# Demodulation rows of a conditioned attention kernel: products with a repeated column, exp(-log/2) on ScalarE, and a new split of the first batch's key work

### Which function is being tuned?

```python
style  = s @ aff_w.T + aff_b                                   # per batch, 256 values
w_mod  = w[None] * style[:, None, :]
demod  = rsqrt(sum(w_mod * w_mod, axis=2) + 1e-8)              # per batch, one per output feature
kx     = einsum('bni,boi->bno', x, w_mod * demod[:, :, None]) + b
# q = k = v = kx, 16 heads of 16; at each token the heads attend to each other:
A      = softmax(einsum('bnhd,bnjd->bnhj', q, k) / 4)
out    = einsum('bnhj,bnjd->bnhd', A, v)
x      = x + modulated_linear(out, ...)                        # second style, demod, weights
# adapter: w_down = down * (cond @ down_gamma) + cond @ down_beta, the same for up
x      = x + x + relu(x @ w_down) @ w_up
```

### Which lines change?

The demodulation row of batches 0 and 1 is computed on all partitions at once, from a product of the repeated column of squared styles with the squared weights; the reciprocal root becomes Ln, then Exp with scale -0.5, on ScalarE, and the ScalarE table is chosen by hand. The first bias goes from ScalarE to VectorE. In batch 0 all queries are made by VectorE and the fourth group of keys is copied by GpSimd. The output demodulation and the condition rows are computed later, and on ScalarE the condition rows stand ahead of the first exponentials.

```diff
 # TensorE
-            def demodulation_sums(ko):
...
-            def first_row(e):
...
+            def key_row_sums(e):
+
+                pe.wait_ge(style_sq_ready, 1)
+                pe.wait_ge(w_sq_ready, 1)
+                for k in range(KC):
+                    last = nc.tensor.matmul(ps_att[:, e, 0:F], style_sq[:, 0, k, e:e + 1].to_broadcast([P, P]),
+                                            w_sq[:, 0, k, :], start=(k == 0), stop=(k == KC - 1))
+                last.then_inc(key_row_sums_mm, 1)
+
+            def condition_rows():
+
+                pe.wait_ge(adapter_in_sb, 16)
+                pe.wait_ge(style_sq_ready, 2)
+                pe.wait_ge(w_sq_ready, 2)
+                for k in range(KC):
+                    nc.tensor.matmul(ps_adapter[0:B, 1, DM_K:DM_K + F], style_sq[:, 0, k, :], w_sq[:, 0, k, :],
+                                     start=(k == 0), stop=(k == KC - 1))
+                nc.tensor.matmul(ps_adapter[0:B, 1, DG:DG + 2 * HID], condT, cond_w[:, 0:2 * HID],
+                                 start=True, stop=True).then_inc(cond_mm, 1)
+                nc.tensor.matmul(ps_adapter[0:B, 0, :], condT, cond_w[:, 2 * HID:COND_COLS],
+                                 start=True, stop=True).then_inc(cond_mm, 1)
+
+            def output_demodulation_sums():
+
                 for m in range(KC):
                     for k in range(KC):
-                        last = nc.tensor.matmul(ps_adapter[:, ko, m * B:(m + 1) * B], w_sq[:, ko, k, m * P:(m + 1) * P],
-                                                style_sq[:, ko, k, :], start=(k == 0), stop=(k == KC - 1))
+                        last = nc.tensor.matmul(ps_att[:, 0, m * B:(m + 1) * B], w_sq[:, 1, k, m * P:(m + 1) * P],
+                                                style_sq[:, 1, k, :], start=(k == 0), stop=(k == KC - 1))
                 last.then_inc(demod_mm, 1)
...
             styles(0)
             keep_clock(P)
-            demodulation_sums(0)
+            key_row_sums(0)
+            key_row_sums(1)
             styles(1)
-            keep_clock(P)
-            pe.wait_ge(ident_ready, 1)
-            first_row(0)
-            demodulation_sums(1)
             keep_clock(2 * P)
             project(0, 0)
             project(0, 1)
-            first_row(1)
             condition_rows()
+            output_demodulation_sums()
 # ScalarE
-            nc.scalar.activation(warm_table[:, :], eps_bias[:, 0:1], ACT.Sqrt)
+            nc.scalar.preload_act_table_set("natural_log_exp_and_others")
+            nc.scalar.activation(warm_table[:, :], eps_bias[:, 0:1], ACT.Ln)
...
+            def key_row(e):
+
+                act.wait_ge(key_row_sums_mm, e + 1)
+                nc.scalar.activation(ps_att[:, e, F:2 * F], ps_att[:, e, 0:F], ACT.Ln,
+                                     bias=eps_bias[:, 0:1]).then_inc(log_ready, 1)
+                act.wait_ge(log_ready, e + 1)
+                nc.scalar.activation(ps_att[:, e, F:2 * F], ps_att[:, e, F:2 * F], ACT.Exp,
+                                     scale=-0.5).then_inc(key_row_ready, 1)
...
             squares(0)
             act.dma_start(adapter_sb[:, :], adapter_in).then_inc(adapter_in_sb, 16)
-            demodulation_root(0)
+            key_row(0)
+            key_row(1)
             squares(1)
-            seed_bias(0)
-            demodulation_root(1)
-            nc.scalar.activation(warm_table[:, :], eps_bias[:, 0:1], ACT.Exp)
+            output_weights(0)
             act.wait_ge(adapter_in_sb, 16)
             residual_input(0)
-            output_weights(0)
             act.wait_ge(masks_ready, 1)
             act.wait_ge(keys_zero, 1)
             spread_keys(0, 0)
             spread_keys(0, 1)
             seed_bias(1)
+            condition_rows()
             exponentials(0, 0)
-            condition_rows()
+            output_demodulation()
             exponentials(0, 1)
 # GpSimd
-            place_queries(0, 0)
-            place_queries(0, 1)
+            first_key_copy(0)
+            first_key_copy(1)
 # VectorE
             styles(0)
             masks()
-            styles(1)
-            demodulation(0)
+            first_bias()
             dve.wait_ge(wk_in, 16)
             key_weights(0)
-            demodulation(1)
+            styles(1)
             for b in range(NB):
                 keys(0, b)
-                second_queries(b)
-                last_key_copies(0, b)
+                queries(b)
             values(0)
             key_weights(1)
             softmax_shift(0, 0)
```

More of the change, by code:

```diff
@@ L96, in build @@
         style_sq = sb("style_sq", 2, KC, B)
-        demod = sb("demod", 2, KC, B)
+        demod = sb("demod", KC, B)
         eps_bias = sb("eps_bias", 1)
@@ L164, in build @@
         style_sq_ready = sem("style_sq_ready")
-        root_ready = sem("root_ready")
+        log_ready = sem("log_ready")
         demod_ready = sem("demod_ready")
-        first_rows_mm = sem("first_rows_mm")
+        key_row_sums_mm = sem("key_row_sums_mm")
+        key_row_ready = sem("key_row_ready")
+        rows_log = sem("rows_log")
         rows_ready = sem("rows_ready")
@@ L182, in build @@
         key_k_ready = sem("key_k_ready")
-        dve_key_k_ready = sem("dve_key_k_ready")
-        dve_key_q_ready = sem("dve_key_q_ready")
+        last_key_ready = sem("last_key_ready")
         val_ready = sem("val_ready")
@@ L257, in _ @@
             place_values(0)
-            sp.wait_ge(rows_ready, 2)
+            sp.wait_ge(rows_ready, 3)
             sp.dma_start(rows_dram, rows[0:B, :]).then_inc(rows_stored, 16)
@@ L298, in keep_clock @@
                 nc.tensor.matmul(ps_scores_flat[:, 0:n], filler[:, 0:P], filler[:, 0:n], start=True, stop=True)
-            def demodulation_sums(ko):
-                pe.wait_ge(style_sq_ready, ko + 1)
-                pe.wait_ge(w_sq_ready, ko + 1)
+            def key_row_sums(e):
[5 more added lines that the diff above has]
+                last.then_inc(key_row_sums_mm, 1)
@@ L347, in scores @@
                     if not isinstance(e, Batch):
-                        pe.wait_ge(dve_key_k_ready, after(e, 2, b + 1))
-                    if not isinstance(e, Batch) and e == 0:
-                        pe.wait_ge(dve_key_q_ready, b + 1)
+                        pe.wait_ge(last_key_ready, after(e, 2, b + 1))
                     if e >= 1:
@@ L502, in step @@
                 scores(e + 1)
+            pe.wait_ge(ident_ready, 1)
             scores(0)
@@ L546, in condition_rows @@
             def condition_rows():
                 act.wait_ge(cond_mm, 1)
+                nc.scalar.activation(rows[0:B, 0:F], ps_adapter[0:B, 1, DM_K:DM_K + F], ACT.Ln,
+                                     bias=eps_bias[0:B, 0:1]).then_inc(rows_log, 1)
+                nc.scalar.activation(rows[0:B, DG:UG], ps_adapter[0:B, 1, DG:UG], ACT.Copy).then_inc(rows_ready, 1)
+                act.wait_ge(rows_log, 1)
+                nc.scalar.activation(rows[0:B, 0:F], rows[0:B, 0:F], ACT.Exp, scale=-0.5).then_inc(rows_ready, 1)
@@ L549, in condition_rows, with output_demodulation @@
+                act.wait_ge(cond_mm, 2)
                 nc.scalar.activation(rows[0:B, UG:ROWS], ps_adapter[0:B, 0, :], ACT.Copy).then_inc(rows_ready, 1)
-                act.wait_ge(cond_mm, 2)
-                nc.scalar.activation(rows[0:B, 0:UG], ps_adapter[0:B, 1, 0:UG], ACT.Copy).then_inc(rows_ready, 1)
-                act.wait_ge(rows_ready, 2)
+                act.wait_ge(rows_ready, 3)
                 nc.scalar.activation(warm_table[:, :], eps_bias[:, 0:1], ACT.Exp).then_inc(out_ready, OUT_FIRST)
-            def seed_bias(e):
[L557 to L562, removed]
+            def output_demodulation():
+                act.wait_ge(demod_mm, 1)
+                flat = demod[:, :, :].rearrange("p m e -> p (m e)")
+                nc.scalar.activation(flat, ps_att[:, 0, 0:KC * B], ACT.Ln, bias=eps_bias[:, 0:1]).then_inc(log_ready, 1)
+                act.wait_ge(log_ready, 3)
+                nc.scalar.activation(flat, flat, ACT.Exp, scale=-0.5).then_inc(demod_ready, 1)
@@ L563, in seed_bias @@
+            def seed_bias(e):
+                act.wait_ge(val_ready, after(e - 1, 2, 2))
+                act.wait_ge(keyT_ready, after(e - 1, 2, 2))
                 nc.scalar.activation(ps_proj[:, :, :].rearrange("p b (u f) -> p (b u) f", u=NU),
@@ L710, in adapter_weights, with first_key_copy @@
                                         ALU.add).then_inc(adapter_ready, 1)
+            def first_key_copy(b):
+                pool.wait_ge(keyT_ready, b + 1)
+                if b == 0:
+                    pool.wait_ge(vals_zero, 1)
+                else:
+                    pool.wait_ge(last_key_ready, b)
+                part = slice((NA - 1) * 32, NA * 32)
+                nc.gpsimd.tensor_copy(key_k[part, b, NA - 1], keyT[part, b]).then_inc(last_key_ready, 1)
             def place_queries(e, b):
@@ L716, in place_queries @@
```

(41 more changed lines are left out.)

### What did one profiled run look like?

The page is one execution under the profiler, slowest core; times in us unless marked ns, Lnnn a source line. Parts: engine busy times, 40 slices in busy tenths (PEclk is TensorE's granted clock), DMA queues, the critical chain, the costliest instruction groups (busy, mean ns, idle before and its releaser), DMA issues.

```text
span 151.3 us, 6003 instructions
## 1 busy us (share of the span) xinstructions
PE 137.1 (91%) x2568; PEld 99.7 (66%) x2568; DVE 118.1 (78%) x186; ACT 108.1 (71%) x184; POOL 59.3 (39%) x71
## 2 busy tenths in 40 slices
PE   6989955965999999999999999999999999999890
PEld 3688644854487747875787668667866686757660
DVE  1130999789287989799979987999899977977643
ACT  3348566982788869886998798888898898655310
POOL 7920431550064830574057505650556055605000
PEclk9955999999999999999999999999999999999999
DMA  4810216104740775069305940594048400840303
GB/s 120 330 73 0 71 72 144 41 4 105 260 129 4 208 225 109 0 188 255 94 0 173 249 115 2 157 252 128 2 141 232 132 0 2 219 145 4 135 3 139
DMA packets 7757, 17.64 MB, mean 117 GB/s; under 512 B 1208, under 2 KB 2104, under 8 KB 7744
## 3 DMA queue, kind: packets, MB, share of 16 engines
q1 hardware_dynamic: 7312, 16.42, 38.2%
q10 hardware_dynamic: 432, 1.05, 1.8%
HBM read 9.05 MB, written 4.22 MB: 88 GB/s over the span
## 4 chain that ended last, share of the span: by engine, by line
PE 81%; DVE 9%; issue 4%; ACT 2%; POOL 2%; DVEq 0%; ACTq 0%
PE ps_proj L338 18%; PE ps_att L407 17%; PE ps_scores L357 10%; PE ps_att L384 9%; PE ps_scores L368 5%; PE ps_adapter L462 5%; PE ps_att L399 4%; PE ps_adapter L473 4%; PE ps_proj L293 2%; PE ps_att L429 2%; PE ps_adapter L306 2%; DVE key_k L797 2%; POOL key_q L718 2%; DVE keyT L778 1%; DVE att L837 1%
## 5 line engine op out<-in xcount | busy, mean ns | idle before, releaser
L718 POOL TENSOR_TENSOR key_q<-keyT,bit_mask 128x512 f32<-128x512 f32 x30 | 32.1, 1090 | 61.5 <-DVE keyT L778 61.4
L608 ACT ACTIVATE key_k<-keyT 32x512 f32<-32x512 f32 x60 | 37.7, 628 | 4.9 <-DVE keyT L778 4.4
L338 PE MATMUL ps_proj<-w_k,xT 128*128 128x256 f32 x128 | 32.4, 400 | 1.2 <-ACT ps_proj L563 1.2
L338 PEld LDWEIGHTS ps_proj<-w_k,xT 128*128 128x128 f32 x128 | 24.5, 200 | 5.0 <-issue 1.3
L407 PE MATMUL ps_att<-attT,w_o 128*128 128x512 f32 x56 | 25.8, 604 | 1.5 <-ACT attT L616 0.7
L577 ACT ACTIVATE probsT<-ps_scores,bit_mask 128x512 f32<-128x512 f32 x32 | 19.2, 679 | 1.5 <-PE ps_scores L368 1.5
L357 PE MATMUL ps_scores<-key_k,key_q 128*32 128x64 f32 x1024 | 17.1, 219 | 3.4 <-issue 1.4
L357 PEld LDWEIGHTS ps_scores<-key_k,key_q 128*32 128x32 f32 x1024 | 15.4, 108 | 6.2 <-issue 3.9
L407 PEld LDWEIGHTS ps_att<-attT,w_o 128*128 128x128 f32 x56 | 10.1, 189 | 12.7 <-issue 10.2
L384 PEld LDWEIGHTS ps_att<-val_k,probsT 128*32 128x32 f32 x1024 | 15.2, 108 | 3.0 <-issue 2.9
L384 PE MATMUL ps_att<-val_k,probsT 128*32 128x64 f32 x1024 | 16.7, 219 | 0.1
(11 more groups left out here) (84 smaller groups left out, 182.3 us busy)
## 6 DMA issues: line engine op xcount, KB each, us to landing
xT<-in_x SPq DMA_DIRECT2D x8, 512.0 KB, 3.3
val_k<-val SPq DMA_DIRECT2D x32, 128.0 KB, 2.4
out<-out_sb SPq DMA_DIRECT2D x16, 256.0 KB, 2.5
row_bc<-batch_rows SPq DMA_DIRECT2D x8, 320.0 KB, 4.7
key_row_bc<-batch_rows SPq DMA_DIRECT2D x6, 128.0 KB, 4.4
adapter_sb<-in_adapter ACTq DMA_DIRECT2D x1, 513.0 KB, 4.3
wT<-in_wT ACTq DMA_DIRECT2D x2, 256.0 KB, 4.7
style_sb<-in_style SPq DMA_DIRECT2D x1, 262.0 KB, 3.8
```

What stands on the lines that cost most here:

```text
L338: last = nc.tensor.matmul(ps_proj[:, b, u * F:(u + 1) * F], xT[:, k, t * P:(t + 1) * P], w_k[:, k, :], start=False, stop=(k == KC - 1), sk ...
L608: last = nc.scalar.activation(key_k[part, b, a], keyT[part, b], ACT.Copy)
L718: last = nc.gpsimd.tensor_tensor(key_q[:, b, :, u, :].rearrange("p r (x l) -> p x r l", l=PAIRS), keyT[:, b], bit_mask[:, u:u + 1].unsquee ...
```

### How long did it take before?

| | |
|---|---|
| time, median of 3 runs | 155.17 us (153.74 to 158.28) |
| the profiled execution's own time | 153.78 us |
| its span in the trace | 151.3 us |
| TensorE (PE) busy | 137.1 us, 91% |
| VectorE (DVE) busy | 118.1 us, 78% |
| ScalarE (ACT) busy | 108.1 us, 71% |
| GpSimd (POOL) busy | 59.3 us, 39% |
| mean granted TensorE clock | 0.977 |

### What was predicted before the run?

The prediction took a serial preamble as the bound until about 23 us, then TensorE, 91% busy. Its terms, 2.4 + 0.9 - 0.7 + 0.7 = 3.3 us off 153.8 us, gave a stated 150.6 us, range 148.8 to 153.2.

### What happened to the run time?

New time over old: 0.9711, so faster.

| | before | changed |
|---|---|---|
| time, median | 154.45 us (153.44 to 158.28, 4 runs) | 149.52 us (148.8 to 150.3, 4 runs) |
| ratio, undisturbed runs | 1 | 0.9711, 95% interval 0.9643 to 0.9779 |
| the profiled execution's own time | 153.78 us | 149.32 us |
| its span | 151.3 us | 146.8 us |

The kernel is faster, by 2.2 to 3.6% by the interval. The page of the changed kernel: its busy times, the clock by slices, and the chain that ended last.

What follows compares the result with a forecast made beforehand.

Steps and rivals of the forecast that it cites:

- the key projection starts 2.4 us earlier: Preamble: row near 7.9 us, weights near 8.9, TensorE free near 9.3 instead of a projection at 11.79; about 2.4 us earlier.
- the clock may stay up: TensorE from 8 us: wider products may keep up the clock, then 0.50 of full speed; up to 1.3 us, 0.7 counted.
- the new split of the first keys: VectorE, first keys: each half loses a 1.15 us copy and gains a 0.69 us query multiply; about 0.9 us less over both.
- the condition rows ahead of the exponentials: ScalarE: condition rows now stand ahead of the first exponentials, counted as 0.7 us given back.
- the preamble's gain shifts the rest bodily: After the preamble: time taken from the start of the first key projection and first softmax should shift everything later bodily.
- The way to slower: Ln and Exp share no table: eight alternations load 1.28 us each, some seven on the path; about 159 us, slower chance 0.05.

### Why was the prediction right on the time and wrong on its parts?

The main cause is TensorE's clock. In the kernel before, TensorE's granted clock fell to 0.50 (1.2 GHz) at 8.0 us and stayed there to about 14.8, after a stretch of passes that stream 8 columns each; the changed kernel streams 256 columns in that place and shows 1.00 (2.4 GHz). With nothing changed in the old kernel but the early passes, which streamed each column 16 times, the clock stayed at 1.00 and the median fell from 155.4 to 151.42 us (ratio 0.978, against 0.971 for the whole change). In the traces this shortened the way from the first key sum to the second half of batch 2's projection, in the loop, by 3.2 of the 4.5 us that the whole change takes off it. With the clock up in both kernels, the rest of the change is worth 1.25 us of that way (37.48 to 36.23). What the shorter path alone is worth with a clock that falls at 8 us was not measured.

- Predicted: the key projection starts 2.4 us earlier, by a shorter path. Measured: 2.83 us earlier, but not by the path alone. From the first sum to the projection it took 5.99 us before, 4.34 in the old kernel with wide passes, and 3.11 in the changed one: taking the clock first, 1.65 us are the clock's and 1.23 the path's.
- Predicted: the clock may stay up, worth at most 1.3 us, counted as 0.7. This is the step that failed. The projection's first half alone gained 1.33 us (3.31 to 1.98), the whole of what was held possible and almost twice what was counted. And the term was sized by that half alone, though the broadcast row, the second sums and the filler ahead of it ran at half clock as well: in the old kernel with wide passes the clock was worth 3.19 us up to the first transposes of probabilities. The 1.65 us of it ahead of the projection had been booked as a shorter path.
- Predicted: the new split of the first keys saves 0.9 us. VectorE's two query multiplies took 1.71 us together and not twice 0.69, and against the changed kernel with the former split 0.56 us was saved up to the transposes. In the whole it was worth nothing that shows: with the former split put back alone the changed kernel took 149.6 us, against 149.52 in other runs.
- Predicted: the condition rows ahead of the exponentials give back 0.7 us. They did not: the lead grew from 4.90 us at the first row maximum (22.60 to 17.70) to 5.06 at the transposes. Before, the same copies stood between the two exponentials, on the same path.
- Predicted: the preamble's gain shifts the rest bodily. Nearly: 5.06 us arrived at the loop and 4.44 left its first pass, since TensorE stood still 0.64 us there, in the middle of a stage, for no cause that the profile shows, where the kernel before stood 0.06 us. From that pass on both kernels run alike.
- The way to slower, a table load at each turn between Ln and Exp, did not come about. The changed kernel has one table load of 1.28 us, at 1.66 us, and the kernel before had two. The Trainium skill, ScalarE: Activation LUTs, section "Table sets: the hidden batching unit", lists one set that holds both functions; the trace, with that one load, agrees.

Sum as predicted: 2.4 + 0.9 - 0.7 + 0.7 = 3.3 us, which from 153.8 gives 150.5 us (150.6 was stated). In the same order the two traces give 2.83 us up to the projection, 1.33 in its first half, 0.90 for the keys and the condition rows together (0.2 was forecast) and a loss of 0.62 at the loop that was not forecast: 4.44 us. So all three gains were larger than forecast, and it is partly luck that the time came within 1.1 us of the forecast, since the loss took a third of that error back. Split by cause, the clock first, the same gain is 3.2 for the clock, 1.2 for the path to the projection and 0.7 for the keys and the order behind it (13.05 us from projection to transposes in the old kernel with wide passes, 12.36 in the changed one), less 0.6 at the loop: 4.5 us.

That the product with a repeated column matters by its width is in part argued. With the row made by narrow sums and an identity product in an otherwise changed kernel the ratio to the kernel before was 0.980 (interval 0.962 to 0.998), and 0.969 (0.959 to 0.979) when those narrow passes, and the styles', were widened: the intervals overlap, and in the traced run of the narrow kernel the clock was low from before its sums to 13.5 us.

### What carries over to other kernels?

When a granted clock falls within the stretch that a change touches, first price the whole stretch at the other level, piece by piece along the chain, before crediting any of it to a shorter path. Where weight loads fill the time of the passes (0.97 of 1.06 us for the eight first sums before), repeating a few moving columns up to 128 costs little (1.16 us for the same eight passes here), and here the clock stayed at 1.00 with it. A gain on the path into a loop has to be followed to the loop's first pass: up to the first transposes of probabilities the new key split saved 0.56 us and the row made directly 0.53, each against the changed kernel without it, and at the second half of the loop's first projection -0.13 and 0.05 us of that were left.

### What did the runs show of the hardware that was not expected?

The clock column does not show every slow stretch. In the changed kernel with its row made by narrow sums it read 1.00 from the start, while eight passes that took 1.16 us with wide columns took 1.73 with narrow ones, and the identity products, alike in both kernels, took 1.71 instead of 0.95 us. The first clock record of that trace stands at 13.51 us, and ahead of its first record a column prints 1.00. At the very start of the kernel before, too, four filler passes of 512 columns took 3.53 us at a column of 1.00, and eight such passes in the output projection took 3.70 us later; its first record, a rise, stands at 4.60 us. Behind the first record, lengths and records agree: in the kernel before, projection passes of 256 columns took 0.63 us up to the recorded rise at 14.84 us and 0.38 behind it. So ahead of the first record the level is to be read from pass lengths. For the same reason a mean clock near 1.00 does not tell that the clock was up (the narrow-sum kernel's trace has 0.997): five of the seven runs of the kernel before show 0.998 to 1.00 and took 154.9 to 156.53 us, and no trace of them is on record, so their clock at 8 us is not known. The Trainium skill, TensorE: Matmul & The Clock Gate, section "Seeing it yourself", warns that a trace's clock events are not to be fully trusted and asks to cross-check the throttled time against a model of what the slow passes cost; here pass lengths were needed for the stretch ahead of the first record, and behind it the events held.

TensorE's waits without a named cause, ahead of the loop and in its first pass, moved with the rest of the schedule (1.4 us between 21 and 47 us before, 3.3 in the changed kernel, 2.2 with the former key split, 2.8 in the old kernel with wide passes). What they wait for was not tried by a run, but the DMA records of the traces point at TensorE's own instructions: all nine such waits of 0.6 us or more in that stretch of the six traces ended 1.22 to 1.39 us after a packet of 16384 bytes on the instruction queue q8 had ended. The wait of 0.64 us in the changed kernel's loop ended at 41.42 us, and the packet before it at 40.03. That such a wait is one for instructions is argued from this, not shown.
